# Weights carried in the routed rows, last batch routed over two rounds, first gate and up products in the attention's last heads

## The edit

Three numbers instead of two stand behind each routed row: the tag, the row number and now the token's weight; the expert stage picks row number and weight together and ScalarE multiplies each slot's result by its weight as it copies it out of PSUM. The rows that come back are only added; VectorE does so for all eight batches and GpSimd for none. The routing of batch 7, and the rounds of the last stage, are interleaved in another order, and the second half of a round's down products moves into the next round. The scatter of batch 6 moves from the attention into the last stage. The first batch's normalised columns, and its gate and up products, are made in the attention's heads 13 to 15 of the last batch, in PSUM banks that both stages now share. In the first feed-forward stage, units 6 and 7 of gate and up stand behind the routing, and the small scale computations wait on semaphores instead of drains.

```diff
-WIDE = D + 2 * K
+WIDE = D + 3 * K
...
     def pool_scale(self, pool, b):
         pool.wait_ge(self.var_ready, at(b + 1))
-        pool.tensor_tensor(self.scale_shift[:, 0, :], self.variance[:, :], self.W["half"][:, :], ALU.pow)
-        pool.drain()
-        pool.tensor_tensor(self.scale_shift[:, 1, :], self.minus_mean[:, :], self.scale_shift[:, 0, :], ALU.mult)
-        pool.drain()
-        pool.tensor_copy(self.norm[:, b, :, :], self.scale_shift[:, :, :]).then_inc(self.scale_ready, 1)
+        pool.tensor_tensor(self.norm[:, b, 0, :], self.variance[:, :], self.W["half"][:, :], ALU.pow).then_inc(self.power, 1)
+        pool.wait_ge(self.power, at(b + 1))
+        pool.tensor_tensor(self.norm[:, b, 1, :], self.minus_mean[:, :], self.norm[:, b, 0, :], ALU.mult).then_inc(self.scale_ready, 1)
...
# Router.dve_place
-            dve.tensor_tensor(self.W["weight"][:, b, :], self.weight_raw[:, :, :].rearrange("p j k -> p (j k)"),
-                              self.kept[:, :], ALU.mult)
+            dve.tensor_tensor(self.columns.xn[n][:, :, D + 2 * K:WIDE], self.weight_raw[:, :, :],
+                              self.kept[:, :].rearrange("p (j k) -> p j k", k=K), ALU.mult).then_inc(self.tags_ready, 1)
...
# Experts.act_steps, results
-            act.activation(self.slot_out[n % self.SLOTS][:, :, :], self.ps_y[n % 2][:, :, :], ACT.Copy).then_inc(self.out_ready, 1)
+            act.wait_ge(self.row_ready, self.at(q + 1))
+            for r in range(self.PAIRS):
+                op = act.activation(self.slot_out[n % self.SLOTS][:, r, :], self.ps_y[n % 2][:, r, :], ACT.Copy,
+                                    scale=self.row[n % self.SLOTS][:, r, 1:2])
+            op.then_inc(self.out_ready, 1)
...
# Experts.dve_steps, rows
-            dve.tensor_tensor(self.my_rows[:, :, :], self.mine[:, :, :], self.slot_in[r][:, :, D + K:WIDE], ALU.mult)
-            dve.drain()
-            dve.tensor_reduce(self.row[:, :], self.my_rows[:, :, :], AX.X, ALU.add)
+            dve.tensor_tensor(self.my_rows[:, :, :, :], self.mine[:, :, :].unsqueeze(2).to_broadcast([P, self.PAIRS, 2, K]),
+                              self.slot_in[r][:, :, D + K:WIDE].rearrange("p r (v k) -> p r v k", k=K), ALU.mult)
             dve.drain()
...
-            dve.tensor_scalar(self.row_at[r][:, :], self.row[:, :], float(NOWHERE), None, ALU.add).then_inc(self.row_ready, 1)
+            dve.tensor_reduce(self.row[r][:, :, :], self.my_rows[:, :, :, :], AX.X, ALU.add)
+            dve.drain()
+            dve.tensor_scalar(self.row_at[r][:, :], self.row[r][:, :, 0], float(NOWHERE), None, ALU.add).then_inc(self.row_ready, 1)
...
# first feed-forward stage, TensorE (DENSE = NB - 2)
-                    gate_up(b, 0)
+                    if b < DENSE:
+                        gate_up(b, 0)
...
+                gate_up(DENSE, 0)
+                gate_up(DENSE, 1)
                 table(NB - 1)
-                down(NB - 1)
+                gate_up(DENSE + 1, 0)
+                gate_up(DENSE + 1, 1)
+                down(DENSE)
+                down(DENSE + 1)
...
# first feed-forward stage, GpSimd, scale of the first batch (the two small operations go to VectorE)
-                    pool.tensor_scalar(variance_y[:, :], moments_y[:, :, 1], EPS, None, ALU.add)
-                    pool.tensor_scalar(minus_mean_y[:, :], moments_y[:, :, 0], -1.0, None, ALU.mult)
-                    pool.drain()
-                    pool.tensor_tensor(norm_y[:, 0, :], variance_y[:, :], W["half"][:, :], ALU.pow)
-                    pool.drain()
+                    pool.tensor_tensor(norm_y[:, 0, :], variance_y[:, :], W["half"][:, :], ALU.pow).then_inc(power_y, 1)
+                    pool.wait_ge(power_y, 1)
...
# attention, GpSimd
                 columns1.pool_scale(pool, NB - 2)
-                router.pool_dispatch(pool, NB - 2, 0)
-                for n in range(2):
-                    router.rows_sent(pool, n, NB // 2 - n)
...
# attention, TensorE (NEXT = 13)
+                def next_layer(half):
+                    pe.wait_ge(next_lo, 1)
+                    if half == 0:
+                        pe.wait_ge(exp_ready, at(HEADS))
+                    else:
+                        pe.wait_ge(pt_ready, at(HEADS))
+                    for q in (2 * half, 2 * half + 1):
+                        for n, w in enumerate((W["gate"], W["up"])):
+                            for d in range(C):
+                                mm = split_product(pe, W["gate_up"][:, q, n, :], [v[:, d, q * P:(q + 1) * P] for v in w],
+                                                   [x[:, d, :] for x in W["xt0"]], d == 0, d == C - 1)
+                    mm.then_inc(next_gate_up, 1)
...
+                    if is_last(i, c) and c % H > NEXT:
+                        next_layer(c % H - NEXT - 1)
                     if exists(i, c):
                         outputs(i, c)
...
# last feed-forward stage, GpSimd
                 columns1.pool_scale(pool, LAST)
+                router.pool_dispatch(pool, LAST - 1, 0)
                 router.pool_dispatch(pool, LAST, 1)
                 pool.wait_ge(W["routed_zeroed"], 4 * DMA)
                 experts.pool_steps(pool)
-                for n, b in enumerate(POOLS):
...
# last feed-forward stage, TensorE
-                def round_(b, u, between=lambda: None):
-                    shared.pe_gate_up(pe, b, u, 0)
+                def round_(b, u, between=lambda: None, late=lambda: None):
+                    if b > 0:
+                        shared.pe_gate_up(pe, b, u, 0)
+                    between()
                     if exists(b + 1):
                         columns.pe_transposes(pe, b + 1, 1 - u)
-                    between()
-                    shared.pe_gate_up(pe, b, u, 1)
-                    for half in range(2):
-                        shared.pe_down(pe, b, half)
+                    if b not in (0, EARLY):
+                        shared.pe_down(pe, b - 1, 1)
+                    if b > 0:
+                        shared.pe_gate_up(pe, b, u, 1)
+                    late()
+                    shared.pe_down(pe, b, 0)
...
# last feed-forward stage, VectorE (AFTER = {4: (), 5: (0, 1), 6: (2, 3), 7: (4, 5)}, SUMMED = 6)
                 def routed(b):
 
-                    dve.drain()
                     dve.wait_ge(gather_dma[b], DMA)
-                    combine(dve, W, gathered[b], b, combined)
+                    rows = gathered[b][:, :, :].rearrange("p (j k) d -> p j k d", k=K)
+                    dve.tensor_tensor(sums[:, :, :, :], rows[:, :, 0:2, :], rows[:, :, 2:4, :], ALU.add)
+                    dve.drain()
+                    dve.tensor_tensor(total[:, :, :], sums[:, :, 0, :], sums[:, :, 1, :], ALU.add)
+                    dve.drain()
+                    dve.tensor_tensor(W["x"][:, b, :, :], W["x"][:, b, :, :], total[:, :, :], ALU.add).then_inc(combined, 1)
+                    dve.drain()
...
-                    round_(b, b % 2, close=lambda: routed(own[b - EARLY]))
-                for b in own[NB - EARLY:]:
+                    round_(b, b % 2, close=lambda: [routed(r) for r in AFTER[b]])
+                shared.dve_add(dve, LAST)
+                for b in range(SUMMED, NB):
                     routed(b)
```

More of the change, by code:

```diff
@@ L286, in __init__ @@
         self.weight_raw = m.sb("weight_raw", [P, J, K])
-        self.scatter_at = [m.sb(f"scatter_at{n}", [P, J * K], U32) for n in range(ring)]
+        self.scatter_at = W["scatter_at"]
         self.logits_t_psum, self.logits_psum, self.rank_psum = m.sems("logits_t_psum logits_psum rank_psum")
@@ L529, in __init__ @@
         self.mine = m.sb("mine", [P, PAIRS, K])
-        self.my_rows = m.sb("my_rows", [P, PAIRS, K])
-        self.row = m.sb("row", [P, PAIRS])
+        self.my_rows = m.sb("my_rows", [P, PAIRS, 2, K])
+        self.row = [m.sb(f"row{n}", [P, PAIRS, 2]) for n in range(SLOTS)]
         self.row_at = [m.sb(f"row_at{n}", [P, PAIRS], U32) for n in range(SLOTS)]
@@ L854, in first_ffn_phase @@
         mask = m.sb("mask", [P, J, E], BF16)
-        chosen_rank = m.sb("chosen_rank", [P, J, K, E])
+        slot_t = [m.sb(f"slot_t{n}", [P, PAIRS, C, P]) for n in range(2)]
+        chosen_rank = slot_t[0][:, :, :, :].rearrange("p r c m -> p (r c m)").rearrange("p (j k e) -> p j k e", j=J, k=K)
         rank = m.sb("rank", [P, NB, J * K])
@@ L1598, in _ @@
                                  ).then_inc(gather_dma[b], DMA)
[L1599 to L1604, removed]
+                for b in range(NB):
+                    sp.wait_ge(combined, at(b + 1))
                     sp.dma_start(a["out"].rearrange("b (j p) d -> b p j d", p=P)[b], W["x"][:, b, :, :]).then_inc(out_dma, DMA)
@@ L1647, in _ @@
                     round_(b, b % 2)
+                shared.pe_down(pe, LAST, 1)
             @block.scalar
@@ L1710, in _ @@
+                round_(1, 1, lambda: router.dve_choose(dve, LAST), lambda: router.dve_place(dve, LAST, 1, LAST // 2))
                 for b in range(2, EARLY):
```

(45 more changed lines are left out.)

159 lines of the change are left out of this document (74 added, 85 removed).

## The computation

```python
# x: 8 batches x 256 tokens x 256; three residual blocks, each behind a layer norm
x = x + 0.5 * ffn(layernorm(x))
x = x + attention(layernorm(x))      # 16 heads of 128, 4 key/value heads, softmax
x = x + 0.5 * ffn(layernorm(x))

def ffn(flat):                       # 2048 tokens, 64 experts, top 4, capacity 64, hidden 64
    scores = softmax(flat @ Wr + bias);  w, eid = top4(scores);  w = w / w.sum()
    pos = running position of each token within its expert;  valid = pos < 64
    xb[eid, pos] = flat[token]
    y = (silu(xb @ Wg) * (xb @ Wu)) @ Wd
    out[token] += y[eid, pos] * (w * valid)
    return out + sum over 2 shared experts of (silu(flat @ Sg) * (flat @ Su)) @ Sd
```

## The kernel as it stood

| what | before |
|---|---|
| median of 3 runs | 867.83 us (864.71 to 868.79) |
| profiled execution: own time, span | 866.08 us, 864.2 us |
| mean granted TensorE clock | 0.978 |
| TensorE busy | 783.8 us (91%) |
| VectorE, ScalarE, GpSimd busy | 611.1, 519.0, 374.1 us |
| attention: from, to | about 186 us, 701 us |
| expert quads of the last stage, from the first gate product to the last down product | 755.8 us to 803.1 us |
| last write of `x` ends | 861.7 us |

### Profiler output for the unedited kernel

How to read it: one execution, slowest core, us unless ns; L and a number is a source line. 1 busy time by engine, 2 the same in 40 slices (tenths; PEclk the granted TensorE clock), 3 DMA queues, 4 the chain that set the end, 5 groups by cost and what they waited for, 6 DMA issues and landing times. The chain is left out here.

```text
span 864.2 us, 19687 instructions
## 1 busy us (share of the span) xinstructions
PE 783.8 (91%) x6713; PEld 735.4 (85%) x6713; DVE 611.1 (71%) x1603; ACT 519.0 (60%) x1394; POOL 374.1 (43%) x511
## 2 busy tenths in 40 slices
PE   2996999968999999999999999999999949999955
PEld 2896788957899999999999999999999948888855
DVE  5675344646777888888988888888887834555598
ACT  3552444316777877877878878878878732244210
POOL 3677750337530364454444543643022040346382
PEclk9999899989999999999999999999999979999978
DMA  9570697534910001101100100100000039845561
GB/s 291 206 268 14 214 342 238 172 105 161 360 64 1 26 26 51 36 16 45 44 8 30 51 2 22 50 5 13 1 7 5 2 104 310 233 126 163 210 265 49
DMA packets 86340, 93.67 MB, mean 108 GB/s; under 512 B 6840, under 2 KB 78778, under 8 KB 86050
## 3 DMA queue, kind: packets, MB, share of 16 engines
q1 hardware_dynamic: 76832, 72.17, 26.1%
q0 software_dynamic: 9216, 20.11, 7.2%
q10 hardware_dynamic: 194, 0.14, 0.1%
HBM read 63.78 MB, written 38.14 MB: 118 GB/s over the span
## 5 line engine op out<-in xcount | busy, mean ns | idle before, releaser
L427 POOL DMA_INDIRECT slot_x<-route_xn,route_scatter_at x64 | 63.1, 985 | 169.2 <-DVE route_xn L413 152.1
L2098 ACT ACTIVATE attn_prob<-attn_ps_s,attn_neg_max 128x256 f32<-128x256 f32 x256 | 118.6, 470 | 24.2 <-DVE attn_neg_max L2191 23.7
L2119 ACT ACTIVATE attn_ot_hi<-attn_ps_o,all_bias 128x256 fp32r<-128x256 f32 x128 | 60.5, 472 | 64.6 <-PE attn_ps_o L62 63.3
L2196 DVE TENSOR_TENSOR attn_prob_t_lo<-attn_ps_pt,attn_prob_t_hi 128x512 fp32r<-128x512 f32 x128 | 87.3, 682 | 0.5 <-ACT attn_prob_t_hi L2106 0.5
L2191 DVE TENSOR_REDUCE attn_neg_max<-attn_ps_s 128x2 f32<-128x512 f32 x128 | 86.9, 679 | 0.0
L2217 DVE SCALAR_TENSOR_TENSOR attn_ot_lo<-attn_ps_o,all_bias,attn_ot_hi 128x256 fp32r<-128x256 f32 x128 | 61.3, 479 | 33.3 <-ACT attn_ot_hi L2119 32.0
L2002 PE MATMUL attn_ps_pt<-all_ident,attn_prob 128*128 128x128 f32 x512 | 77.1, 273 | 3.3 <-DVE attn_prob L2212 2.7
L2028 PE MATMUL attn_ps_y<-all_wo_hi,attn_ot_lo 128*128 128x256 f32 x256 | 75.8, 296 | 3.4 <-DVE attn_ot_lo L2217 3.2
L2106 ACT ACTIVATE attn_prob_t_hi<-attn_ps_pt 128x512 fp32r<-128x512 f32 x128 | 76.5, 598 | 0.4 <-PE attn_ps_pt L2002 0.4
L61 PE MATMUL attn_ps_o<-attn_prob_t_lo,attn_vals_hi 128*128 128x256 f32 x256 | 72.4, 283 | 0.0
L62 PE MATMUL attn_ps_o<-attn_prob_t_hi,attn_vals_hi 128*128 128x256 f32 x256 | 72.4, 283 | 0.0
(11 more groups left out here) (376 smaller groups left out, 2646.5 us busy)
## 6 DMA issues: line engine op xcount, KB each, us to landing
routed<-all_zeros SPq DMA_DIRECT2D x4, 2048.0 KB, 19.0
experts_weights<-routed SPq DMA_DIRECT2D x8, 1024.0 KB, 13.5
slot_x<-all_zeros SPq DMA_DIRECT2D x3, 1408.0 KB, 10.7
experts_slot_in<-slot_x SPq DMA_DIRECT2D x16, 264.0 KB, 3.1
ffn_weights<-in_L_ffn_Wg SPq DMA_DIRECT2D x16, 256.0 KB, 4.4
ffn_weights<-in_L_ffn_Wu SPq DMA_DIRECT2D x16, 256.0 KB, 4.8
ffn_weights<-in_L_ffn_Wd SPq DMA_DIRECT2D x16, 256.0 KB, 5.8
slot_y<-ffn_slot_out SPq DMA_DIRECT2D x16, 256.0 KB, 5.3
```

What stands on the lines that cost most here:

```text
L427: pool.indirect_dma_start(self.W["slot_x"], bass.IndirectOffsetOnAxis(ap=self.scatter_at[n][:, jk:jk + 1], axis=0), self.columns.xn[n][:, ...
L2098: op = act.activation(prob[c % 2][:, j, :], ps_s[c % 2][:, j, :], ACT.Exp, bias=neg_max[c % 2][:, j:j + 1], accum_out=row_sum[c % 2][:, j: ...
L2196: dve.tensor_tensor(prob_t[c % 2][1][:, :, :], ps_pt[c % 2][:, :, :], prob_t[c % 2][0][:, :, :].bitcast(F32), ALU.subtract).then_inc(pt_re ...
```

## Forecast, written ahead of the run

Attention and both feed-forward stages were taken to run at a nearly always busy TensorE, leaving holes and the tail to win. Sum: 868 - 6 + 3 - 7 - 4 = 854 us, range 846 to 861.

## Timing with the edit

Run time went down by 2.4%.

The changed kernel takes 844.93 us (median of 4 runs, 844.02 to 848.74) against 866.98 us before (4 runs; the 867.83 us above is the median of the first three): a ratio of 0.9755, 95% interval 0.9717 to 0.9794, 22 us less. The profiled execution has a span of 843.3 us, 20.9 us under the one before. The forecast was 854 us with a range of 846 to 861.

What follows compares the result with a forecast made beforehand.

Steps and rivals of the forecast that it cites:

- First feed-forward stage and first batch's scale: Two gate and up units fill the wait for gathered slots, first batch's scale loses two operations: 4 us saved, least certain.
- Between attention and experts: From the attention's last heads through the last feed-forward stage's opening: put at 6 us saved.
- 2.5 us lost in the attention's last heads: First batch's gate and up products enter heads with 3.3 us TensorE idle; attention ends some 2.5 us later.
- about 3 us gained from the scatter: At the attention's end, the penultimate scatter no longer holds the stage's end: about 3 us given back.
- 5.4 us from 48 products that leave the last stage: First batch's gate and up matmuls, 0.11 us apart, leave the last feed-forward stage: 5.4 us.
- 1.5 us from reordered down products: Between attention and experts, reordered down products save about 1.5 us.
- Expert stage: Slot stores wait for row numbers; a loop of about 3.2 us per quad that took 3.0: 3 us lost over 16.
- Tail: Behind the last hidden: VectorE's plain adds, 2.8 us a batch; four sums, one shared add 12 us, output 3: 7 saved.
- The forecast way to a slower kernel: Expert loop at 3.8 us a quad (13 us lost), no products absorbed at attention's end, last four sums exposed: 870 us.

## Review

### Why the kernel became faster, and where the prediction was wrong

The kernel went from 866.98 to 844.93 us (ratio 0.9755, 0.9717 to 0.9794). Two causes carry it, each shown by undoing it.

The first is the drains between GpSimd's tiny scale operations. With them put back the kernel took 856.5 us (ratio to before 0.9849), and the attention's seventh batch ended 7.5 us later than in the changed kernel; with the same operations and semaphore waits in the drains' place it took 847.0 us on the same chip. So the drains are worth 9.6 us.

The second is the weight carried in the routed rows, which leaves only plain sums behind the experts. With the weights taken out, and GpSimd summing three of the eight batches again, the kernel took 856.8 us (0.9839), 9.8 us over that run with semaphore waits on the same chip, and the stretch behind the last expert product was 63.0 us instead of 53.7. With the same shares and places but the weights in the rows that stretch was 51.5 us, so the weights alone are worth 11.5 us there. The whole time of the run without them overstates this a little: its attention began 4.4 us late, which nothing edited explains.

In the profiled executions 9.9 us were saved up to the seventh attention batch, 4.3 us from there to the experts, 0.7 us lost in the experts, 7.4 us saved behind them, 20.9 us together. These are single executions: where kernels have the same work ahead of it, the start of the attention still scattered by 5 us, the opening of the last stage by 1 us, and the stretch behind the experts by 0.2 us.

The prediction was 854 us, range 846 to 861; the direction was right, the gain was 22 us instead of 14, and the time fell 1 us below the range. By the profiled executions the saving was 6.9 us more than forecast, of which the first part gave 5.9, the experts 2.3 and the tail 0.4, and the part between attention and experts took 1.7 back. Point by point:

- **First feed-forward stage and first batch's scale: 4 us forecast, 9.9 us measured up to the seventh batch.** This is the step that failed. It priced the scale as two operations fewer, while the timeline of before had the price in plain sight: between GpSimd's operations at 174.30 and 177.98 us lay 3.44 us of "issue", and ScalarE's normalisation and TensorE's transposes stood behind it. TensorE's last products behind this wait ran at a granted clock of 0.50 and took 3.41 us instead of 1.99. The step also looked only at the first batch: the same drains in the scale of the attention's first prepared batch lasted 2.98 us, TensorE waited 2.0 us behind them, and the first batch ended another 2.6 us earlier in the changed kernel. With the drains back these returned as 3.44 and 2.60 us. Two units of gate and up, moved behind the routing to fill a wait, were the other half of the step, and were not tried alone. In the trace the first slots' transposes come 1.3 us later (88.18 us after, 86.91 before) and the first expert down product 1.1 us earlier (93.58, 94.72). With the units moved but the drains back the attention began 2.0 us earlier than before, which is less than the 5 us by which this mark scatters: what they carried stays open.
- **Between attention and experts: 6 us forecast, 4.3 us measured.** Its terms were 2.5 us lost in the attention's last heads, about 3 us gained from the scatter, 5.4 us from 48 products that leave the last stage, and 1.5 us from reordered down products. They add up to 7.4 us, and 6 was put down, without a reason. The heads lost 3.7 us (52.7 to 56.4 us), 3.3 of them by the products. The scatter put back opens a gap of 2.2 us against 0.3 between the attention's last add and the next stage's first load, so it is worth 1.9 us at most. The wrong term is the 5.4 us: with the 48 gate and up products put back in the last stage, its opening was as short (44.8 against 45.3 us), the heads were 3.3 us shorter, and the kernel took 841.2 us (ratio to before 0.9703, 0.9659 to 0.9747). In the changed kernel TensorE waits 6.0 us at the stage's start for the last batch's normalised rows, so the products cost nothing there, and do cost 3.3 us in the heads. What the trace points to instead is their input: with the first batch's columns made in the attention and the products left in the last stage, the first product started 1.1 us behind that stage's first weight load, and in the kernel before it started 6.1 us behind it (710.46 and 704.38 us). The opening shrank from 50.0 to 45.3 us. Neither these columns nor the new order of the rounds was undone alone, so how the 4.7 us divide between them is not shown.
- **Expert stage: 3 us lost forecast, 0.8 us measured (47.3 to 48.1 us from first gate to last down product).** The forecast saw a loop: ScalarE's and VectorE's work on one quad, the row numbers, then the scaled copies that wait for them, 3.2 us in all. The loop was rightly seen. The chain of waits of the changed kernel runs through just it from 771 us on, but it takes 3.04 us, against TensorE's 3.01:

```profile
771.86 0.29 ACT experts_tanh L700
772.17 0.29 DVE experts_gate L750
772.53 0.28 DVE experts_hidden L756
772.82 0.30 DVEq L767
773.15 0.17 DVE experts_mine L765
773.39 0.17 DVE experts_my_rows L768
773.64 0.17 DVE experts_row L774
773.89 0.18 DVE experts_row_at L776
774.24 0.30 issue
774.54 0.23 ACT experts_slot_out L711
774.90 0.28 ACT experts_tanh L700
```

From one tanh at 771.86 us to the next at 774.90 us: the hidden and row work took 1.53 us, not 1.6, and the next tanh starts 0.73 us after the two scaled copies begin (at 774.17 us), where 0.9 us was counted for them.
- **Tail: 7 us forecast, 7.4 us measured.** This step was right in its parts too. Plain adds take 2.6 us a batch, not 2.8; four sums and one shared add behind the last shared-expert hidden product took 11.9 us, and 2.5 us more passed to the end, where 12 and 3 were forecast. That all eight sums on VectorE are the best share was not so: with three of the eight plain sums given back to GpSimd the stretch is 51.5 us instead of 53.7, although the second of VectorE's three adds then takes 1279 ns in the mean instead of 692.
- **The forecast way to a slower kernel** (a quad of 3.8 us, nothing absorbed in the heads) did not come: a quad takes 3.04 us.

What stays open is why the drains took 3 us in some places and 0.14 us in others of the same program. VectorE was busy for most of those waits, but in the attention's first batch it had been idle for 1.4 us when the wait of 2.98 us ended. Another pattern fits more of them. In the attention of the kernel before, GpSimd's power operation began within 3 us of the end of one of its own gather or scatter instructions wherever the drain behind it lasted 0.8 us or more (seven times, six of them within 0.3 us and 0.80 to 1.05 us long), and 14 us or more behind the last one wherever the drain took 0.15 us or less (seven times). With the drains put back, the six right behind a scatter took 0.91 to 2.73 us. The 3.44 us came 7.8 us behind the last gather, however, and a drain of 0.15 us in the last stage 5.1 us behind the last scatter. No run tells the two apart. Nor was it tried what drains cost in the other GpSimd work.

### What to carry to other kernels

An "issue" wait of some microseconds between two tiny operations is a cost by itself where other engines stand behind it: look for a drain there and put a semaphore wait on the first operation in its place. Multiply by a weight where a pass over the data is made anyway and another engine has time for it, so that the last engine of the kernel has only sums left; then see whether a second engine can take a share even at a slowed rate. Work moved out of a stage pays nothing if TensorE has a hole there, as here: leave the work to fill the hole, and see whether its inputs can be made ahead.

### What was not expected of the hardware

- A drain on GpSimd, behind operations on 128 x 2 numbers, held it for 3.44, 2.98 and 2.60 us; a semaphore wait in the same place took 0.07 to 0.09 us. Seven of the fourteen drains behind the power operation in the attention of the kernel before took 0.15 us or less.
- A VectorE add of 0.69 us with both inputs in SBUF took 2.70 us beside a GpSimd add and ended 0.56 us after it, and yet the tail with the sums shared between the two engines was 2.2 us shorter.
- With the 48 gate and up products put back in the last stage, TensorE resumed at 692.37 us at the lower of its two levels: the granted clock was 0.50 (1.2 GHz) from 691 to 697 us, 0.80 to 699 us and 1.00 (2.4 GHz) behind that, and it worked without a pause meanwhile. In the changed kernel it resumed at 699.8 us, with pauses, and had 0.50 until 707 us, 0.61 to 708 us and 1.00 behind that. Counted from the stage's first weight load the full clock came back about 7 us after it with the products there, and about 13 us after it without them.
